# A three-part decoder layer on one core: eight PSUM banks shared by all products, weight blocks in halves, and a new order

### What does this kernel compute?

```python
# self attention: 16 heads of 32, rmsnorm and rope on q and k, causal
q, k, v = jnp.split(x @ Wqkv, 3, axis=-1)
scores = jnp.einsum('bqhd,bkhd->bhqk', q, k) * scale
probs = jax.nn.softmax(jnp.where(mask, scores, -jnp.inf), axis=-1)
x = _layernorm(x + jnp.einsum('bhqk,bkhd->bqhd', probs, v).reshape(b, s, h) @ Wo)
# cross attention: 8 heads of 16 token rows, scores of 512 x 512
qk = jnp.einsum('bdm,bdn->bmn', qh, kh) * scale
x = _layernorm(x + jnp.einsum('bmn,bcn->bcm', jax.nn.softmax(qk, axis=-1), vh).reshape(b, c, m))
# linear layer, both operands quantised to fp8 and back
x = _layernorm(x + x_deq @ w_deq.T)
```

### What does the change do?

All eight banks become one tensor. The table that gave three banks to the linear layers now names a bank for every use: 32 score products, 16 pairs of banks for the pair products, and two PV groups. Each user waits for whoever held its bank before in TensorE's program order. `cross_scores` so waits for the former holders of two banks. The Wqkv weights are loaded, cast and split in six half blocks, no longer in three blocks. The constant rows are set at chosen places of VectorE's list, and the banks that hold PV groups are zeroed at the start. The step lists of all engines have a new order; `cross_scores` is mostly in stage 4 (it was in 3) and the transposed scores mostly in stage 6 (they were in 5). The core of the diff:

```diff
-        st = [bank(f"st{i}") for i in range(2)]
-        pv = bank("pv")
-        mx = es.enter_context(nc.psum_tensor("mx", [P, 2, 512], F32))
-        banks = [bank(f"bank{i}") for i in range(3)]
+        psum = es.enter_context(nc.psum_tensor("psum", [P, 8, 512], F32))
+        banks = [psum[:, i, :] for i in range(8)]
-        d_w = [sem(f"d_w{i}") for i in range(3)]
+        d_w = [sem(f"d_w{i}") for i in range(6)]
...
         DVE_STEPS = steps("""
...
-            cross_max:11@4 cross_max:12@4 quant_magic:0@6 cross_max:13@4 rope_terms:1@0
-            cross_max:14@4 cross_shift:0@4 cross_max:15@4 cross_turn:0@5 cross_max:0@3
-            cross_shift:1@4 cross_max:1@3 self_recip:0@1 cross_max:2@3 self_norm:0@1 self_max:0@0
-            cross_max:3@3 add_ffn:0@6 cross_max:4@3 add_ffn:1@6 self_max:1@0 cross_max:5@3""")
+            cross_max:14@5 quant_magic:0@7 rope_terms:0@0 cross_shift:0@5 cross_max:15@5
+            cross_max:0@4 cross_max:1@4 cross_turn:0@6 rope_terms:1@0 cross_max:2@4 cross_max:3@4
+            cross_max:4@4 add_ffn:0@7 add_ffn:1@7 cross_max:5@4 cross_shift:1@5 cross_max:6@4
...
+        SC_BANK = "74507562465430305602602232324721"
+        MX_BANK = "01 45 56 01 45 56 56 34 12 67 12 01 12 56 12 56"
...
+        def before(name, b):
+            turns, at = HELD[BANK[name]], AT[name, b.b]
...
+            turn, batch = turns[at - 1]
...
+            if turn not in OWN:
+                return nth(turn, bank_free, "free", b, batch)
+            sem, per, n = OWN[turn]
+            return Point((turn[:2], 0), sem, per, b, batch * per + n)
...
+        def both(n):
+            low, high = BANK[f"mxa{n}"], BANK[f"mxb{n}"]
+            return psum[:, low:high + 1:high - low, :]
...
             def cross_max(b, n):
...
-                v.tensor_reduce(cols, mx[:], AX.X, ALU.max, negate=True).then_inc(mx_free, 1)
+                v.tensor_reduce(cols, both(n), AX.X, ALU.max, negate=True).then_inc(mx_free, 1)
...
             def cast_w(b, k):
                 act.wait_ge(d_w[k], 16)
-                a.activation(w_h[:, :, k * D:(k + 1) * D], pp[:, k], ACT.Copy).then_inc(u_cast, 1)
+                block, half = k // 2, slice(KC // 2 * (k % 2), KC // 2 * (k % 2 + 1))
+                a.activation(w_h[:, half, block * D:(block + 1) * D], pp[:, block, half], ACT.Copy).then_inc(u_cast, 1)
...
             def cross_scores(b, n):
...
-                pe.wait_ge(mx_free, b.n(N_MX, n))
+                for point in last_of(before(f"mxa{n}", b), before(f"mxb{n}", b)):
+                    pe.wait_ge(*point)
...
             def cross_scores_T(b, n):
...
-                pe.wait_ge(st_free, b.n(N_SC, n - 1))
-                t.matmul(st[n % 2][:], kst[:, h, i * P:(i + 1) * P], qst[:, h, :],
+                pe.wait_ge(*before(f"sc{n}", b))
+                t.matmul(at(f"sc{n}"), kst[:, h, i * P:(i + 1) * P], qst[:, h, :],
                          start=True, stop=True).then_inc(st_full, 1)
...
             def cross_pv(b, unit):
...
                 if i == 0:
-                    pe.wait_ge(pv_free, b.n(GROUPS, g))
+                    pe.wait_ge(*before(f"pv{g}", b))
```

More of the change, by code:

```diff
@@ L207, in post_ln_decoder_kernel @@
+            ld_sh2:0@5 st_qpair:0@2 ld_qst:1@5 ld_cx:0@3 st_sh2:1@5 ld_qpair:0@3 ld_kst:1@5
+            ld_sh2:1@5 st_out:0@7""")
         POOL_STEPS = steps("""
[L208 to L211, removed]
@@ L254, in post_ln_decoder_kernel @@
-        BANK = {
[3 rows of a table removed]
+            layer_rstd:0@2 quant_unit:0@7 mean_square:0@0 quant_round:0@7 rope_sum:0@0
+            mean_square:1@0 quant_round:1@7 part_low:0@0 query_low:0@2 mask:0@1 rope_sum:1@0
+            mask:1@1 part_low:1@0 mask:2@1 mask:3@1 causal:0@0 oT_low:0@1 layer_rstd:2@7
+            causal:1@0 cross_scale:0@6 cross_scale:1@6 add_cross:0@6 context_rest:0@3
+            context_rest:1@3 causal:2@0 layer_rstd:1@6 causal:3@0""")
+        ACT_STEPS = steps("""
+            probs:9@6 probs:10@6 xT_high:0@0 scores_out:3@1 probs:11@6 layernorm:1@7 probs:12@6
+            probs:13@6 layernorm:0@2 probs:14@6 square:0@0 probs:15@6 probs:16@6 probs:17@6
+            probs:18@6 query_high:0@2 square:1@0 probs:19@6 part_high:0@0 probs:20@6 probs:21@6
+            self_probs:0@1 xdT_high:0@7 self_probs:1@1 value:0@0 part_high:1@0 self_stack:0@0
+            probs:22@6 self_probs:2@1 self_probs:3@1 probs:23@6 self_stack:2@0 probs:24@6
+            probs:25@6 self_stack:1@0 probs:26@6 scores_out:0@0 probs:27@6 probs:28@6 probs:29@6
+            oT_high:0@1 probs:30@6 probs:31@6 scores_out:1@0 probs:0@5 self_stack:3@0
+            context_out:0@4 layernorm:2@7 probs:1@5 context_high:0@3 probs:2@5 probs:3@5 probs:4@5
+            scores_out:2@0 context_high:1@3 probs:5@5 probs:6@5 probs:7@5 probs:8@5""")
@@ L258, in post_ln_decoder_kernel @@
+        BANK = {
[5 rows of a table added]
+        SC_BANK = "74507562465430305602602232324721"
+        MX_BANK = "01 45 56 01 45 56 56 34 12 67 12 01 12 56 12 56"
+        BANK.update({f"sc{n}": int(i) for n, i in enumerate(SC_BANK)})
+        BANK.update({f"mx{q}{n}": int(sorted(pair)[i]) for n, pair in enumerate(MX_BANK.split())
+                     for i, q in enumerate("ab")})
         OPENS = {("x_T", 0): "xT", ("proj_q", 0): "q", ("proj_k", 0): "k", ("proj_v", 0): "v",
@@ L263, in post_ln_decoder_kernel @@
             for k in range(n)})
+        OPENS.update({("cross_scores_T", n): f"sc{n}" for n in range(N_SC)})
+        OPENS.update({("cross_scores", n): f"mxa{n}" for n in range(N_MX)})
+        OPENS.update({("cross_pv", KC * g): f"pv{g}" for g in range(GROUPS)})
         ALSO = {"pvo": ("pvs",)}
-        TURNS = [[(turn, stage) for name, k, stage in PE_STEPS if (name, k) in OPENS
-                  for turn in (OPENS[name, k],) + ALSO.get(OPENS[name, k], ()) if BANK[turn] == i]
-                 for i in range(3)]
+        ALSO.update({f"mxa{n}": (f"mxb{n}",) for n in range(N_MX)})
+        OPENS.update({("turn_wf", c): f"wt{c}" for c in range(KC)})
+        ALSO["wt3"] = ("wpeak",)
+        OWN = {f"sc{n}": (st_free, N_SC, n + 1) for n in range(N_SC)}
+        OWN.update({f"mx{q}{n}": (mx_free, N_MX, n + 1) for n in range(N_MX) for q in "ab"})
+        OWN.update({f"pv{g}": (pv_free, GROUPS, g + 1) for g in range(GROUPS)})
         LAST = max(stage for table in (SP_STEPS, POOL_STEPS, ACT_STEPS, DVE_STEPS, PE_STEPS)
@@ new lines, in post_ln_decoder_kernel @@
+        POOL_FILL = order("""
+            mean_square:0/0 rope_sum:0/0 mean_square:1/0 part_low:0/0 rope_sum:1/0 part_low:1/0
+            causal:0/0 mean_square:0/1 causal:1/0 rope_sum:0/1 causal:2-3/0 part_low:0/1
+            context_rest:0/0 mean_square:1/1 rope_sum:1/1 mask:0-1/0 part_low:1/1 mask:2-3/0
+            oT_low:0/0 context_rest:1/0 causal:0-2/1 layer_rstd:0/0 causal:3/1 mean_square:0/2
+            rope_sum:0/2 mean_square:1/2 part_low:0/2 mask:0/1 query_low:0/0 mask:1/1 rope_sum:1/2
+            mask:2-3/1 part_low:1/2 oT_low:0/1 causal:0-1/2 layer_rstd:0/1 causal:2-3/2
+            query_low:0/1 mean_square:0/3 rope_sum:0/3 mean_square:1/3 part_low:0/3 mask:0-1/2
+            rope_sum:1/3 mask:2-3/2 part_low:1/3 oT_low:0/2 causal:0-1/3 context_rest:0/1
+            layer_rstd:0/2 causal:2-3/3 context_rest:1/1 mean_square:0/4 rope_sum:0/4
+            mean_square:1/4 part_low:0/4 mask:0-1/3 rope_sum:1/4 query_low:0/2 mask:2-3/3
+            part_low:1/4 oT_low:0/3 causal:0-2/4 layer_rstd:0/3 causal:3/4 mean_square:0/5
+            context_rest:0/2 rope_sum:0/5 mean_square:1/5 part_low:0/5 mask:0-1/4 query_low:0/3
+            rope_sum:1/5 mask:2-3/4 part_low:1/5 context_rest:1/2 oT_low:0/4 causal:0-2/5
+            layer_rstd:0/4 causal:3/5 mean_square:0/6 rope_sum:0/6 mean_square:1/6 part_low:0/6
+            mask:0/5 query_low:0/4 rope_sum:1/6 cross_scale:0/0 mask:1/5 part_low:1/6 mask:2-3/5
+            causal:0/6 oT_low:0/5 causal:1/6 cross_scale:1/0 add_cross:0/0 context_rest:0/3
+            layer_rstd:1/0 causal:2/6 context_rest:1/3 causal:3/6 layer_rstd:0/5 quant_unit:0/0
+            mean_square:0/7 quant_round:0/0 rope_sum:0/7 quant_round:1/0 part_low:0/7
+            mean_square:1/7 mask:0-1/6 rope_sum:1/7 mask:2-3/6 part_low:1/7 causal:0/7
+            cross_scale:0/1 query_low:0/5 oT_low:0/6 cross_scale:1/1 causal:1/7 layer_rstd:2/0
+            causal:2/7 add_cross:0/1 context_rest:0/4 layer_rstd:0/6 context_rest:1/4 causal:3/7
+            layer_rstd:1/1 mean_square:0/8 quant_unit:0/1 rope_sum:0/8 mean_square:1/8
+            quant_round:0/1 part_low:0/8 quant_round:1/1 query_low:0/6 mask:0/7 rope_sum:1/8
+            mask:1/7 cross_scale:0/2 part_low:1/8 mask:2-3/7 oT_low:0/7 causal:0/8 layer_rstd:2/1
+            cross_scale:1/2 causal:1/8 context_rest:0/5 add_cross:0/2 causal:2/8 context_rest:1/5
+            layer_rstd:1/2 causal:3/8 quant_unit:0/2 layer_rstd:0/7 mean_square:0/9
+            quant_round:0/2 rope_sum:0/9 mean_square:1/9 part_low:0/9 quant_round:1/2 mask:0/8
```

(141 more changed lines are left out.)

927 lines of the change are left out of this document (415 added, 512 removed), and 8 rows, old and new, of the table BANK.

### What did one profiled run look like?

The page is one execution under the profiler, slowest core; times in us unless marked ns, Lnnn a source line. Parts: engine busy times, 40 slices in busy tenths (PEclk is TensorE's granted clock), DMA queues, the critical chain, the costliest instruction groups (busy, mean ns, idle before and its releaser), DMA issues.

```text
span 2882.0 us, 77185 instructions
## 1 busy us (share of the span) xinstructions
PE 2743.4 (95%) x20769; PEld 1341.7 (47%) x20769; DVE 2623.3 (91%) x4038; ACT 2233.4 (77%) x4036; POOL 1609.2 (56%) x2257
## 2 busy tenths in 40 slices
PE   6799999999999999999999999999999999999986
PEld 4544444444444444444444444444444444444421
DVE  7689999999999999999999999999999999998995
ACT  4468788788788788887888887888888888778775
POOL 4446566556556556556556555555555555555543
PEclk8899999999999999999999999999999999999998
DMA  2244444444444444444444444444444444444561
GB/s 100 81 130 151 133 134 136 150 138 135 151 138 134 152 142 130 154 142 127 155 144 131 152 143 128 154 144 134 148 145 131 147 146 137 140 150 126 160 185 51
DMA packets 382299, 396.90 MB, mean 138 GB/s; under 512 B 84369, under 2 KB 313745, under 8 KB 382097
## 3 DMA queue, kind: packets, MB, share of 16 engines
q1 hardware_dynamic: 382096, 394.95, 44.6%
HBM read 208.68 MB, written 186.12 MB: 137 GB/s over the span
## 4 chain that ended last, share of the span: by engine, by line
PE 68%; DVE 19%; issue 7%; ACT 2%; POOL 1%; DMA 1%; SPq 1%; ACTq 0%; DVEq 0%; POOLq 0%
PE bank L1474 18%; PE st L1616 13%; PE pv L1628 12%; PE mx L1602 9%; DVE nm L1314 8%; PE bank L1525 3%; PE bank L1567 2%; DVE yc L1421 2%; PE bank L1467 2%; PE bank L1644 2%; PE bank L1539 2%; PE bank L1645 2%; DVE ropeA L1351 2%; PE bank L1570 1%; ACT pp L1138 1%
## 5 line engine op out<-in xcount | busy, mean ns | idle before, releaser
L1138 ACT ACTIVATE pp<-st 128x512 f32<-128x512 f32 x2048 | 1164.4, 596 | 233.3 <-PE st L1616 220.4
L1314 DVE TENSOR_REDUCE nm<-mx 128x2 f32<-128x1024 f32 x1024 | 1239.0, 1210 | 89.6 <-PE mx L1602 82.1
L1616 PE MATMUL st<-qst,kst 98*128 98x512 f16 x2048 | 738.0, 385 | 23.7 <-ACT pp L1138 21.8
L1628 PE MATMUL pv<-pp,vT 128*17 128x512 f32 x4096 | 537.8, 597 | 0.0
L1602 PE MATMUL mx<-kpair,qpair 64*128 64x512 bf16 x2048 | 399.5, 386 | 44.3 <-DVE nm L1314 36.9
L1474 PE MATMUL bank<-w_h,xT_h 128*128 128x512 f32 x768 | 417.5, 544 | 13.9 <-DVE xT_l L1343 8.1
L1616 PEld LDWEIGHTS st<-qst,kst 98*128 98x128 bf16 x2048 | 179.3, 97 | 401.8 <-issue 202.1
L1602 PEld LDWEIGHTS mx<-kpair,qpair 64*128 64x128 f16 x2048 | 99.0, 92 | 494.0 <-DVE nm L1314 275.6
L1062 POOL TENSOR_SCALAR_AFFINE_SELECT sm<-sm 128x512 f32<-128x512 f32 x256 | 162.8, 636 | 272.9 <-ACT sm L1181 271.3
L1474 PE MATMUL bank<-w_h,xT_l 128*128 128x512 f32 x768 | 307.7, 401 | 0.0
L1474 PE MATMUL bank<-w_l,xT_h 128*128 128x512 f32 x768 | 306.6, 399 | 0.0
(11 more groups left out here) (154 smaller groups left out, 5092.9 us busy)
## 6 DMA issues: line engine op xcount, KB each, us to landing
qst<-q_rows SPq DMA_DIRECT2D x128, 320.0 KB, 3.5
kst<-k_rows SPq DMA_DIRECT2D x128, 320.0 KB, 3.7
kpair<-k_pair_rows SPq DMA_DIRECT2D x256, 128.0 KB, 2.7
qpair<-q_pair_rows SPq DMA_DIRECT2D x256, 128.0 KB, 2.8
k_pair_rows<-kpl SPq DMA_DIRECT2D x64, 384.0 KB, 2.5
q_pair_rows<-qpl SPq DMA_DIRECT2D x64, 384.0 KB, 2.7
q_rows<-qpl SPq DMA_DIRECT2D x64, 384.0 KB, 3.8
k_rows<-kpl SPq DMA_DIRECT2D x64, 384.0 KB, 2.6
```

The costliest lines, as they stand in the source:

```text
L1138: a.activation(pp[:, unit % 3, j, :], st[n % 2][:], ACT.Exp, scale=CROSS_SCALE).then_inc(st_free, 1)
L1314: v.tensor_reduce(cols, mx[:], AX.X, ALU.max, negate=True).then_inc(mx_free, 1)
L1616: t.matmul(st[n % 2][:], kst[:, h, i * P:(i + 1) * P], qst[:, h, :], start=True, stop=True).then_inc(st_full, 1)
L1628: last = t.matmul(pv[32 * j:32 * j + XD + 1, :], vT[b.i][:, i, GROUPS * j + g, :], pp[:, unit % 3, j, :], start=(i == 0), stop=(i == KC - 1))
```

### What were the times without the change?

| What | Value |
|---|---|
| profiled execution | 2883.74 us |
| span of it | 2882.0 us |
| TensorE (PE) busy | 2743.4 us, 95% |
| VectorE (DVE) busy | 2623.3 us, 91% |
| ScalarE (ACT) busy | 2233.4 us, 77% |
| GpSimd (POOL) busy | 1609.2 us, 56% |
| `cross_max`, L1314 | 1024 reductions, 1210 ns each |
| VectorE idle before L1314 | 89.6 us, 82.1 us of it until a pair product came |
| ScalarE idle before `probs`, L1138 | 233.3 us, 220.4 us of it until a score product came |

### What did the forecast say?

The prediction took VectorE to bound the loop, with TensorE close behind. From 2889 us it took 36 for the loop and 3 for the start and added 2 for fill and drain: 2852 us, range 2810 to 2895.

### Did it help?

New time over old: 0.9963, so close to no change.

The kernel after takes 2878.49 us (median of seven runs, 2871.76 to 2881.21) against 2887.87 us before on the same chip: a ratio of 0.9963 with a 95% interval of 0.9953 to 0.9973. It is faster by 0.37%, or 9 us, where 37 us were expected. Its profiled execution took 2875.41 us, with a span of 2873.7 us.

What follows compares the result with a forecast made beforehand.

Steps and rivals of the forecast that it cites:

- The ends: Fill and drain: microseconds won by the reordered fill and the drain lengthened by later cross scores cancel, at 2 us cost.
- The loop: Over 52 loop batches: 0.7 us gained a batch, mainly VectorE's wait for pair products, -36 us; at most 1.6 a batch.
- its 40.1 us of work a batch: VectorE in the loop: its 40.1 us of work a batch stays, as the change takes no arithmetic away.
- The start: Start of the kernel: halving the first weight block's 6.72 us transfer on the chain gains about 3 us.
- The case for a slower kernel: Shared-bank waits cost TensorE 0.5 us a batch, deeper drain another 10 us: 2925 us; chance of slower 0.17.

Runs made afterwards that it cites:

- plain ends: Fill and drain replaced by the loop's own order, cut off at first and last batch: old kernel 2931.19 us, new kernel (wf transposes and split kept together) 2914.54 us.
- only the load of x moved: New kernel with the next round's load of x issued ahead of the output's store, fill and drain adapted: 2891.43 us, ratio 1.0009 to the kernel before.

### Why the prediction missed

The forecast was 2852 us, with 2810 to 2895 as the range. It came out at 2878.49 us, inside the range and on the side forecast, but with a gain of 9 us where 37 were expected. The main cause is the end of the run: behind the loop the new kernel takes 26.9 us longer than the old one, where the forecast gave all changes of fill and drain together a cost of 2 us.

**The ends: this step failed.** The forecast let the better fill and the deeper drain cancel, at a cost of 2 us. Measured between the profiled runs, 29.2 us are gained in the loop, 6.0 us before it (halved weight blocks included), and 26.9 us are lost behind it; 8.3 us are left. The new lists run cross attention further behind self attention. The last of a batch's row maxima starts 113 us after its sum of self attention with x before the change and 144 us after it (batches 10, 30 and 50), so it comes 31 us later, or 0.7 of a batch. The last batch is through self attention at 2719.3 us instead of 2773.1, yet 154 us are still to come instead of 109.

The two ends do not cancel, because the work that moves costs more at the end than it saves in the fill. Behind the loop VectorE has 20.1 us more busy time (268.5 instead of 248.4 us) of the 26.9. In the fill it has 29.5 us less (294.9 instead of 324.4 us), but it stands idle for 23.5 us more there (88.3 instead of 64.8 us), so only 6.0 us come back. What the fill waits for instead was not traced.

Three runs bear on this. Putting cross attention a full batch later in the old kernel, in the same order, made the part behind the loop 30.5 us longer, with 29.5 us more VectorE work in it, and the part before it 10.2 us shorter, with 29.4 us less. Its total rose by 71 us, because the loop was slowed by another effect, 0.86 us a batch, so the cost of the lag is read from the parts and not from the total. Its row maxima come 47 us later behind self attention. By that rate the 31 us of the new lists would cost some 20 us at the end, an estimate (30.5 x 31 / 47); the other 7 us of the 26.9 were not traced. Replacing the tuned fill and drain by plain ones in both the old and the new kernel left the difference behind the loop as it was: 25.5 us with plain ends (with 25.3 us more VectorE work), 26.9 us with tuned ones. The rival, that the new drain is badly ordered, therefore falls. In time the new lists with plain ends took 2914.54 us against 2931.19 us for the old ones, 16.7 us less, where a loop gain alone would have given 26 or more; the two profiled runs lie 24.2 us apart, so the parts are good to several us only. Nor is it TensorE's clock: the granted clock behind the loop is 0.96 before and after the change, and where cross attention was put a batch later, it was 0.94 against 0.93.

**The loop: nearly right in size, not in its account.** The forecast gave the loop 0.7 us a batch, mainly from VectorE no longer waiting for pair products, and let its 40.1 us of work a batch stay. The loop went from 43.08 to 42.50 us a batch, 29.2 us over 51 batches. VectorE's wait for pair products did fall from 44.4 to 4.6 us in 1800 us, and its wait for GpSimd's causal step from 23.0 us to nothing. But new waits came up, 35.5 us for the transposed x and 17.4 us for the linear layer's product. In the loop VectorE stands idle for 146.3 us before (2196.8 - 2050.5) and 148.5 us after (2167.6 - 2019.1), 2.9 us a batch in both. What shrank is its busy time, from 40.2 to 39.6 us a batch, which the forecast held constant. So it is in part luck that the size came out near 0.7 us. Three items in VectorE's busy time from 600 to 2400 us stand out. Row maxima that follow each other directly overlap in the record, five times a batch and by 84 ns each, 0.4 us a batch. That needs the next pair product to be ready: before the change, and with the limit of one pair put back, none overlap. The bit step of the quantising (`yc`) fell from 1258 to 418 ns, 0.8 us a batch. The four groups of shift operations (`sh`) grew by 0.5 us a batch, from 106.6 to 127.9 us in all.

The new order needs the free banks. With the old limit of one unread pair put back by a single wait, the new kernel took 3341.30 us, and with the limit on the scores as well 3480.25 us. That the banks alone would bring the gain is not shown, as the old order was not run with them. Nor is it shown that VectorE bounds the loop: the chain that ended last ran through TensorE for 68% of the span before and 45% after, through VectorE for 19% and 24%.

**The start: right for the first block, lost by the last.** Halved weight blocks were to win 3 us. The casts of the weights, before and then after, by the view of `w_h`:

```profile
L1131 ACT ACTIVATE w_h<-pp x3: 1909/1910/1913, 8.1 to 19.1; 128x2048 fp32r<-128x2048 f32 x3
```

```profile
L1137 ACT ACTIVATE w_h<-pp x6: 1052/1060/1066, 5.1 to 23.6; 128x1024 fp32r<-128x1024 f32 x6
```

The first cast starts 3.0 us earlier, as forecast. The last one ends at 24.7 us instead of 21.0, and the first batch's sum with x starts at 75.6 us instead of 72.2. The halving was not run without the new order, so its own worth stays open. The loop began 6.0 us earlier all the same, with less cross attention done by then.

**The case for a slower kernel: half right.** It gave the deeper drain 10 us and waits on shared banks 0.5 us a batch. The drain cost more than that, 26.9 us. A loss through shared banks did not show, as the loop got shorter.

### What carries over to other kernels?

Price a new order of a software pipeline in three parts: the loop by its time a batch, and both ends by how far the late stages run behind the early ones. For each end ask what VectorE, or whichever engine is busiest there, still has to do and how much of that part it stands idle. In the old kernel a batch of lag cost 30.5 us at the end and gave back 10.2 us in the fill, so at 0.6 us gained a batch it takes some 35 batches to earn the net 20 us back. Count busy time and idle time of the busiest engine apart: a wait that is removed can come back at another step, as it did here. A buffer limit on an in-order engine can cost more than the waits of the engine that frees the buffer, since everything behind the blocked instruction waits with it; here it was 463 us, where the waits of the freeing engine had been put at 160 us at most.

### What did the runs show of the hardware?

**A stop of ScalarE at the turn of the loop.** Every second batch, where the loop turns, ScalarE stands still. The mean over 24 or 25 turns is 2.17 us in the old kernel with plain ends, 1.44 us in the new kernel, 2.46 us with only the load of x moved, and 2.08 + 1.46 us with cross attention a batch later in the old kernel. ScalarE's own order was not touched in the last two. The longer stops come to 0.51 and 0.68 us more a batch. Each comes with a transfer of instructions. The rows of the instruction queue (transfers, MB, share of the DMA engines' time) around one stop of the old kernel with plain ends (1273.8 to 1276.1 us), and around the first and the second stop with cross attention later (1279.1 to 1281.4 and 1281.5 to 1283.5 us):

```profile
q14 instruction: 1, 0.01, 1.1%
```

```profile
q14 instruction: 1, 0.01, 0.9%
```

```profile
q14 instruction: 1, 0.01, 1.8%
```

At all these turns ScalarE goes on 1.5 to 2.2 us after the start of such a transfer. For which engine a transfer is, the traces do not tell. The Trainium skill, page "Runtime: NRT & Kernel Launch", section "Instruction fetch mechanics", says that a taken branch to a page of code that is not loaded forces a fetch by DMA before the engine can go on. The traces agree in that the stop comes once for each turn of the loop and together with a transfer of instructions. No run here took the branch away.

**VectorE's records stretch beside GpSimd's.** The bit step of the quantising took 1.23 us before, under an operation of GpSimd on two inputs that ends at 1184.02 us, and 0.42 us after. Before, then after:

```profile
1182.86 1.16 POOL L1056 TENSOR_TENSOR qkn<-ropeA,qkn 128x512 f16<-128x512 f32 x1 [0.43 <-ACT qkn L1156]
1183.07 1.23 DVE L1421 TENSOR_SCALAR yc<-yq 128x512 int32<-128x512 int32 x1
```

```profile
1159.90 0.42 DVE L1434 TENSOR_SCALAR yc<-yq 128x512 int32<-128x512 int32 x1
```

After the change it is a shift on 16 columns that takes 1.27 us, from 1162.34 to 1163.61, beside an operation of GpSimd from 1162.30 to 1163.58; the shortest of its kind take 0.17 us. So a new order moves such stretches from one step to another, and VectorE's work is not a constant. No run changed GpSimd's order alone.

**VectorE's records overlap.** Two maxima in a row take less than twice one (1211 ns each). VectorE's timeline after:

```profile
1187.40 2.32 DVE L1327 TENSOR_REDUCE nm<-psum 128x2 f32<-128x1024 f32 x2
```

The second starts about 0.1 us before the record of the first ends. The page of the profile shows it too: it counts 1214.0 us for 1024 maxima after the change, less than 1024 x 1.211 = 1240.1 us, and 1239.0 us before, with no such overlap (1024 x 1.210 = 1239.0 us). The Trainium skill, page "Perfetto Trace Analysis", section "Summary: the profiler window per engine type", says that the window for this engine runs on to the acknowledgement of the write, which fits this line.
